# Tower kernel of a recommender: the last tile of 32 samples becomes two tiles of 16

**Profiler page.** The page is one execution under the profiler, slowest core; times in us unless marked ns, Lnnn a source line. Parts: engine busy times, 40 slices in busy tenths (PEclk is TensorE's granted clock), DMA queues, the critical chain, the costliest instruction groups (busy, mean ns, idle before and its releaser), DMA issues.

```text
span 239.9 us, 1893 instructions; the slowest of 8 cores (233.6 to 239.9 us)
## 1 busy us (share of the span) xinstructions
PE 215.4 (90%) x621; PEld 105.4 (44%) x621; DVE 159.5 (66%) x176; ACT 46.0 (19%) x87; POOL 91.3 (38%) x84
## 2 busy tenths in 40 slices
PE   0057999999999997799999999799999999999996
PEld 0025687745444442343444344234443663434444
DVE  3273656887669940999598806995989369199210
ACT  2013004205103200061014100511123310310012
POOL 3765566575655782558888830000000000000000
DMA  5483285289969999984999769948982699000000
GB/s 107 111 213 87 67 239 163 70 193 236 292 209 267 275 333 282 316 268 109 284 306 302 181 158 257 312 173 241 282 309 67 197 293 344 0 0 0 3 0 0
DMA packets 27896, 45.25 MB, mean 189 GB/s; under 512 B 3988, under 2 KB 8649, under 8 KB 27886
## 3 DMA queue, kind: packets, MB, share of 16 engines
q1 hardware_dynamic: 22982, 41.16, 57.2%
q10 hardware_dynamic: 2344, 3.30, 4.1%
q0 software_dynamic: 2560, 0.66, 3.6%
HBM read 42.12 MB, written 3.00 MB: 188 GB/s over the span
## 4 chain that ended last, share of the span: by engine, by line
PE 43%; DMA 21%; issue 20%; DVE 9%; ACT 3%; SPq 2%; POOL 2%; ACTq 0%; DVEq 0%
PE ps L404 37%; DMA rots<-copies 13%; DMA copies<-rots 7%; DVE z L671 5%; DVE feats L709 2%; POOL rows L362 2%; SPq L330 2%; ACT rots L542 1%; DMA rows<-tables,idx 1%; ACT y L559 1%; PE ps L442 1%; PE ps L426 1%; PE ps L469 1%; PE ps L390 1%; ACT relus L561 1%
## 5 line engine op out<-in xcount | busy, mean ns | idle before, releaser
L404 PE MATMUL ps<-z,w1s 128*128 128x512 f32 (+3 forms) x360 | 145.2, 550 | 1.5 <-DVE z L671 1.4
L362 POOL DMA_INDIRECT rows<-tables,idx x80 | 91.1, 1139 | 49.0 <-DVE z L671 24.1
L404 PEld LDWEIGHTS ps<-z,w1s 128*128 128x128 f32 (+1 forms) x360 | 66.0, 190 | 73.4 <-issue 65.1
L671 DVE TENSOR_TENSOR z<-rots,y 128x1024 f32<-128x1024 f32 (+1 forms) x80 | 87.4, 1150 | 13.4 <-ACT y L559 8.8
L404 PE MATMUL ps<-z,w0s 117*128 117x512 f32 (+1 forms) x126 | 53.3, 566 | 3.3 <-DVE z L671 3.3
L671 DVE TENSOR_TENSOR z<-rots 117x1024 f32<-117x1024 f32 (+1 forms) x20 | 21.2, 1092 | 27.6 <-issue 16.0
L404 PEld LDWEIGHTS ps<-z,w0s 117*128 117x128 f32 x126 | 24.8, 202 | 26.2 <-issue 22.6
L559 ACT ACTIVATE y<-ps,bias 64x512 f32<-64x512 f32 (+1 forms) x18 | 11.4, 633 | 46.5 <-issue 20.1
L381 PE MATMUL ps<-ep,selb 128*128 128x512 bf16 (+1 forms) x9 | 3.3, 366 | 17.0 <-DVE ep L703 16.4
L671 DVE TENSOR_TENSOR z<-ps,rots 117x512 f32<-117x512 f32 (+2 forms) x16 | 13.5, 857 | 6.0 <-PE ps L390 3.6
L526 ACT ACTIVATE parts<-rest 128x160 bf16<-128x160 bf16 (+1 forms) x18 | 5.9, 338 | 45.4 <-DVE rest L679 33.5
(11 more groups left out here) (45 smaller groups left out, 47.1 us busy)
## 6 DMA issues: line engine op xcount, KB each, us to landing
rots<-copies SPq DMA_DIRECT2D x42, 768.0 KB
rots<-copies SPq DMA_DIRECT2D x6, 384.0 KB
rots<-copies SPq DMA_DIRECT2D x7, 256.0 KB
copies<-rots ACTq DMA_DIRECT2D x7, 234.0 KB
rows<-tables,idx POOLq DMA_INDIRECT x80
w1s<-w_all SPq DMA_DIRECT2D x2, 640.0 KB
copies<-rots ACTq DMA_DIRECT2D x7, 156.0 KB
top<-wt SPq DMA_DIRECT2D x1, 512.0 KB
```

Source lines behind the costliest of these rows:

```text
L362: pool.indirect_dma_start(rows[:, t, j * D:(j + 1) * D], None, tables, bass.IndirectOffsetOnAxis(ap=idx[:, at:at + 1], axis=0))\
L404: last = nc.tensor.matmul(acc(layer, t)[:, 0:cols(t)], weights, z[0:r, n % NZ, c, 0:cols(t)], start=first_step and c == 0, stop=final and ...
L671: nc.vector.tensor_tensor(z[0:r, n % NZ, 0:w, 0:c], operand, factor.unsqueeze(1).to_broadcast([r, w, c]), ALU.mult).then_inc(z_made, 1)
```

**Old kernel.**

| what | value |
|---|---|
| time, median of 3 runs | 244.22 us (243.03 to 245.44) |
| profiled execution: its own time | 241.76 us |
| profiled execution: span of its slowest core, core 3 | 239.9 us |
| spans of the other cores | 233.6 to 239.7 us |
| busy: TensorE / VectorE / GpSimd / ScalarE | 215.4 / 159.5 / 91.3 / 46.0 us |
| granted TensorE clock, core 3 | 1.000 |
| one piece of the chain of waits, near the end: weight products one behind another | 62 in 27.39 us, 0.442 us each |

**Computes.**

```python
e = jnp.stack([tbl_f[ids[:, f]] for f in range(39)], axis=1)        # (B, 39, 16)
def _cin_layer(h, h0, W, b):
    z = jnp.einsum('bhd,bmd->bhmd', h, h0)                          # every pair
    z = z.reshape(z.shape[0], -1, z.shape[-1])
    return relu(jnp.einsum('oc,bcd->bod', W, z) + b[None, :, None])
y0 = _cin_layer(e, e, W0, b0)                                       # W0: 128 x 39*39
y1 = _cin_layer(y0[:, :64, :], e, W1, b1)                           # W1: 128 x 64*39
z = jnp.sum(jnp.concatenate([y0[:, 64:, :], y1], axis=1), axis=-1)  # (B, 192)
h = jnp.concatenate([z, dense_ctx], axis=1)
h = jnp.maximum(h @ W_top1 + b_top1, 0.0)
h = jnp.maximum(h @ W_top2 + b_top2, 0.0)
y = h @ W_top3
```

**Change tried.** The list of tile widths ends with two tiles of 16 samples where it had one tile of 32. The number of tiles, `NT`, goes from 9 to 10, and everything that is written in terms of `NT` or of `WIDTHS` follows: tile 8 has 16 samples, tile 9 is new, `PREPARE` gains an entry for tile 9 (segment 7, places 8, 9 and 10), `prepare(9)` and `base_out(9)` enter ScalarE's program in its turn for t = 7, and the last segment is that of tile 9. `MLP_T`, `MLP_TILES` and the split of the samples between the two runs of the network (160 and 96) stay.

```diff
 BT, HALF = 32, 16
-WIDTHS = [HALF, HALF] + [BT] * 7
+WIDTHS = [HALF, HALF] + [BT] * 6 + [HALF, HALF]
 NT = len(WIDTHS)
```

**After the run.** Run time went up by 3.0%.

| | before | the change |
|---|---|---|
| median time | 244.3 us (243.03 to 245.44, 4 runs) | 250.5 us (249.55 to 251.62, 4 runs) |
| ratio | | 1.0298, 95% interval 1.0255 to 1.0341 |
| profiled execution: its own time / span | 241.76 / 239.9 us | 249.62 / 247.8 us |
| busy on the slowest core: TensorE / VectorE / ScalarE | 215.4 / 159.5 / 46.0 us | 219.8 / 163.3 / 48.1 us |

A forecast was written before the change was run, and what follows sets the result against it. TensorE was taken as the bound from 154 us to the end; 244.2 plus a 5.2 us wait less 0.6 us at the end gave 248.8, leaned to 248.5 us, range 245.8 to 251.0 us.

The forecast's parts named there:

- TensorE waits at the network for ScalarE's copy of the dense features: Segment 7, p = 2: dense_in(0) now stands behind prepare(9), which needs rests(9); network starts near 192.8 us, not 187.5.
- The wait is 5.2 us, at least 3.2: TensorE before the network: third half step ends near 191.5, then 1.2 and 0.3 us; 3.2 if copies are never late.
- The sum, 244.2 + 5.2 - 0.6: Whole kernel: time before plus TensorE's wait less the gain at the end, 248.8 us, leaned to 248.5 for earlier copies.
- 108 half-size products equal 54 whole ones: TensorE's weight products of the last tile: about 0.22 us per half product, so 108 equal 54 at 0.44.
- The halved ReLU and sum behind the last product gain 0.6 us: Kernel's end: the ReLU and the 1.02 us sum act on half the columns, about 0.6 us gained.
- the prediction's way to a smaller loss: VectorE passes p = 8 without waiting and the halved tail gains over 1 us: 246.0 us; within 1% had chance 0.17.
- VectorE's extra work fits under TensorE: Two half tiles cost VectorE some 5 us more, but a half step of 0.68 us fits under TensorE's 0.86.

**Why the prediction had the cause right and the size too small.**

The main cause of the measured outcome: ScalarE executes in program order, and the tile count of 10 put `prepare(9)` ahead of `dense_in(0)` in its turn for t = 7; `prepare(9)` waits for `rests(9)`, which VectorE does behind its ninth step of the segment, while TensorE waits for `dense_in(0)` at the third. With that one call moved ahead and the split kept, the kernel took 245.12 us (ratio to before 1.0045, 1.0002 to 1.0088) against 250.5 us (1.0298) with it behind. With no split, but `dense_in(0)` of the kernel before made to wait for VectorE's first step of tile 8, it took 251.44 us (1.028), with a wait that was somewhat longer than the change's.

The prediction said 248.5 us; measured were 250.5 us, or 251.5 us by the ratio (1.0298 x 244.2), which is above the 251.0 us that its range ended with. Point by point:

- *TensorE waits at the network for ScalarE's copy of the dense features.* Right, and shown by moving the call. TensorE stood idle 2.5 us on the cores where tile 8's copies were in time and up to 4.4 us where they were late; none of it is there when the call is moved.
- *The wait is 5.2 us, at least 3.2.* Too much: the distance to the network's first matmul grew by 2.6 to 4.5 us, 4.5 on the slowest core. The relay ran as described, but from the end of VectorE's last full step to the network's start it took 4.98 us there where 5.8 had been added up. VectorE waited 1.88 us for tile 8's first copies, close to the 2.0 estimated, but not a second time at p = 8; its three half steps took 1.81 us for 2.1, and from `rests(9)` to the network it was 1.28 us for 1.5. On three cores VectorE did not wait for the copies at all, and the growth of 2.6 to 2.7 us there lies below the 3.2 given as the least. (The prediction's own times give 5.3 and 3.1 us; the slip of 0.1 changes nothing.)
- *The sum, 244.2 + 5.2 - 0.6, prices the wait by its length alone.* This step failed, by omission: it had no term for TensorE's clock. Behind the wait the granted clock was 0.61 over 4 us on the slowest core, and the network's matmul pairs came 0.53 us apart for 0.27. From the network's start to the end six of eight cores took 54.8 to 55.9 us, the two that kept the clock 53.2 us; on the slowest core this is 1.8 us. In the kernel with the call moved ahead and in one with `rests(9)` done three places earlier, where the network started 0.75 us later than before, all sixteen cores kept the clock there and took 53.1 to 53.3 us.
- *108 half-size products equal 54 whole ones, so TensorE's work stays.* From the network's start to the end it was 53.2 us at full clock instead of 52.4. Of these 0.8 us the half-size products are 0.5: they had been read as 0.22 us each from rows of four, and a run of 56 took 12.84 us where 56 whole ones took 24.78. The other 0.2 us is tile 9's base copy, which the sum had not placed in this stretch; tile 8's, ahead of it, got shorter by as much.
- *The halved ReLU and sum behind the last product gain 0.6 us.* Nothing was gained. The sum was ready 0.66 us earlier, counted from the end of the tile products, but TensorE's own matmuls fill 2.10 us between the last product and the one that needs the sum (2.11 us before), 0.44 us of them matmuls of unused results that both kernels have there, and the shorter branch of the two got shorter. So of the prediction's way to a smaller loss the first half came true, as VectorE did not wait for copies at p = 8 on the slowest core, and the second, a gain of over 1 us at the end, did not.
- *VectorE's extra work fits under TensorE.* Right: with the call moved, TensorE showed no new wait, and the stretch from the network's start to the end was 53.1 to 53.3 us on all cores.

The corrected sum for the slowest core is 4.5 (wait) + 1.8 (clock) + 0.8 (half-size products and the base copy) + 0 (end) = 7.1 us, next to 6.2 us between the medians and 7.3 us by the ratio. Of the 7.9 us between the two profiled spans the other 0.8 lies ahead of the segment: ScalarE's ReLU of tile 6 began at 186.60 us instead of 185.76, where the cores differ by more than that among themselves.

What stays open is how much of the clock's share reaches the kernel's time. In the profiled execution it lies on the slowest core, but no run took it away alone. Three kernels filled a part of the wait with matmuls of unused results and did hold the clock on most cores (the change with 16 of them: 53.2 to 53.3 us to the end on seven of eight). Their times came out at ratios of 1.0353 (the change with 12), 1.0211 (the kernel before with the wait and 16) and 1.0226 (the change with 16), with wide intervals. In all three the writes of tile 8's copies were also seen as done later on many cores, ahead of the wait, so the clock was not the only thing that differed.

**What to carry to other kernels.**

A loop bound that looks like mere tiling also decides, through conditions such as "if t + 2 < NT", which call stands ahead of which in each engine's program: after such a change, list for every engine the calls in the turns where a condition flips, and follow what each waits for. When that shows a new wait of some microseconds on a TensorE that was full, add a term for the clock behind it. And before counting a gain on the last piece of work, see what the other engine does in the same time: only the longer branch counts.

**What the runs showed of the hardware.**

- The clock fell behind waits of 2.5 us on one core and not on another: cores 0 and 4 both stood idle 2.49 us, core 0 then took 54.9 us to the end and core 4 took 53.2 us. Behind waits of 2.96 and 3.02 us in the kernel with no split and `dense_in(0)` made to wait, two cores kept the clock (52.5 and 52.4 us to the end). A wait of that length makes the fall possible, not certain.
- With twelve or sixteen more matmuls in TensorE's program an instruction packet (one packet of 0.02 MB) fell into the stretch in which tile 8's base was written out on 19 of 24 cores, without them on none of 40. The writes were then seen as done 3.4 to 5.0 us behind their last issue instead of 1.9 (half tile) or 2.7 us (whole tile), on 18 of the 19 cores where it fell there and on none of the 45 others. The link is a coincidence in time in every case; what delays the writes was not tried. The Trainium skill, "Runtime: NRT & Kernel Launch", section "Instruction fetch mechanics", says that instructions are refilled over DMA in blocks of 16 KiB, "mostly hidden"; the packet's size agrees, but that the refill is what delayed the writes here is not shown. The Trainium skill, "DMA: Bandwidth & Descriptors", section "Queues, rings and completion order", says that the semaphore increment of a DMA lands only behind all earlier writes of the same DMA engine, also those of other queues; that would fit, and no run here shows it.
